# Loading a graph's adjacency matrix in bands of 1,024 target columns, with the packed codes kept in SBUF

### What does this kernel compute?

```python
h = relu(layernorm(x))
h_prime = (h @ weight.T).reshape(n, 4, 32)
alpha_src = sum(h_prime * att_src, -1)
alpha_dst = sum(h_prime * att_dst, -1)
C = alpha_src[None, :, :] + alpha_dst[:, None, :]
tau = adj.T[..., None] * exp(maximum(0.2 * C, C))
att = tau / sum(tau, axis=1)
out = x + einsum('mnh,nhf->mhf', adj.T[..., None] * att, h_prime).reshape(n, 128) + bias
```

### What was edited?

The ring becomes four buffers of 2 MB, and each holds 512 sources x 1024 targets: a row of a load is 4 KB of one row of `adj` in place of 1 KB. Eight bands of four pairs take 16 chunks each. A chunk's codes go to one of four PSUM buffers, and ScalarE copies each (128 x 256) to `codes`, a double buffer of one band each in SBUF, from which VectorE reads them. While the pairs of one band are worked on, the next band is loaded, four chunks to a slot. The last band is loaded as parts of 4, 2, 1 and 1 tiles (rows of 2 KB, 1 KB, 512 B, 512 B), three chunks in each of the four slots of the band before it and the last four in its own first slot. At most two loads in flight stay. The rest of the diff renames indices and unrolls ScalarE's loop of the first stage.

```diff
-    RING = 8
-    CHUNKS = RING // PAIR
-    CT = T // CHUNKS
+    RING = 4
+    STAGES = 4
+    BAND = 32
+    BANDS = T // WIDE
+    BP = WIDE // PAIR
+    CT = BAND // WIDE
+    CHUNKS = T // CT
+    PER_PAIR = CHUNKS // BP
+    LAST_PACKS = PER_PAIR - 1
+    LEFT = LAST_PACKS * BP
...
-        ring = sb("ring", [P, RING, CT, PAIR * P])
+        ring = sb("ring", [P, RING, BAND * P])
+        codes = sb("codes", [P, 2, WIDE, CODES])
...
-        ps_codes = psum("ps_codes", [P, 2, PAIR, CODES])
+        ps_codes = psum("ps_codes", [P, STAGES, 512])
...
+            def load(band, c):
+
+                k = c % RING
+                if isinstance(band, int):
+                    if c >= IN_FLIGHT:
+                        landed(c - IN_FLIGHT)
+                else:
+                    behind = c - IN_FLIGHT
+                    sp.wait_ge(ring_in[behind % RING], band * (16 * CHUNKS // RING) + (16 * (behind // RING) + 16))
+                at_target = band * (WIDE * P)
+                targets = slice(at_target, at_target + WIDE * P) if isinstance(band, int) else bass.ds(at_target, WIDE * P)
+                sp.dma_start(ring[:, k].rearrange("p (t m) -> p t m", m=WIDE * P),
+                             adj[c * CT * P:(c + 1) * CT * P, targets].rearrange("(t p) m -> p t m", p=P)
+                             ).then_inc(ring_in[k], 16)
...
+            with sp.Fori(1, BANDS - 1) as band:
+                for c in range(CHUNKS):
+                    sp.wait_ge(S["packed"], band * CHUNKS + (c - RING + 1))
                     waited(sp)
-                    load(i, k)
+                    load(band, c)
...
+            def pack_chunk(k, stage, wide):
+
+                halves = ring[:, k].bitcast(BF16).rearrange("p (t b m e) -> p t b m e", b=wide, m=P, e=2)
+                tiles = BAND // wide
+                for b in range(wide):
+                    for t in range(tiles):
+                        at_code = (b * tiles + t) * GPT
+                        last = pe.matmul(ps_codes[:, stage, at_code:at_code + GPT], halves[:, t, b, :, 1],
                                          pack_w[:, :], start=True, stop=True)
+                last.then_inc(S["packed"], 1)
+
+            def pack(band, c):
+
+                if not isinstance(band, int) or band * CHUNKS + c >= STAGES:
+                    pe.wait_ge(S["codes_kept"], band * CHUNKS + (c - STAGES + 1))
+                pe.wait_ge(ring_in[c % RING], band * (16 * CHUNKS // RING) + (16 * (c // RING) + 16))
+                pack_chunk(c % RING, c % STAGES, WIDE)
...
+            def slot(at, s):
+
+                for c in range(PER_PAIR):
+                    pack(at.band + 1, at.pair * PER_PAIR + c)
                     if c == 0:
-                        offsets(i, u)
-                    if c == 1 and back:
-                        sum_edges(*before_last)
+                        offsets(at)
+                    if c == 1 and (s is None or s >= 2):
+                        sum_edges(lagged(at, 2))
                 for b in range(PAIR):
-                    spread(i, u, b)
+                    spread(at, b)
...
+            def keep_codes(band, buffer, c):
+
+                if c == 0 and (not isinstance(band, int) or band >= 2):
+                    act.wait_ge(S["codes_free"], (band - 1) * BP)
+                act.wait_ge(S["packed"], band * CHUNKS + (c + 1))
+                nc.scalar.copy(codes[:, buffer, :, c * CT * GPT:(c + 1) * CT * GPT],
+                               ps_codes[:, c % STAGES, 0:STAGED].rearrange("p (b n) -> p b n", b=WIDE)
+                               ).then_inc(S["codes_kept"], 1)
...
+            def slot(at, s):
+                for c in range(PER_PAIR):
+                    keep_codes(at.band + 1, (at.buffer + 1) % 2, at.pair * PER_PAIR + c)
+                    if c == 1:
+                        if s is None or s >= 3:
+                            store(lagged(at, 3))
+                        if s is None or s >= 2:
+                            exponentials(lagged(at, 2))
+                keep_edges(at)
...
-            def find_codes(i, u, part=None):
-
-                q, n = 2 * i + u, part or 0
+            def find_codes(at, part=None):
+
+                q, n = q_of(at), part or 0
                 st = Steps(S["decode"], E_STEPS, q, n * TILE_STEPS)
-                for k in range(CHUNKS) if part is None else range(part * HALVES, (part + 1) * HALVES):
-                    dve.wait_ge(ring_used[u * CHUNKS + k], i + 1)
+                if at.band == BANDS - 1 if isinstance(at.band, int) else False:
+                    tiles = at.pair * PAIR + (PAIR if part is None else part + 1)
+                    dve.wait_ge(S["codes_kept"], (BANDS - 1) * CHUNKS + tiles * T // BAND)
+                elif at.pair == 0:
+                    dve.wait_ge(S["codes_kept"], at.band * CHUNKS + CHUNKS)
                 both = range(PAIR) if part is None else [part]
-                codes = {b: ps_codes[:, u, b, :] for b in both}
+                codes_of = {b: codes[:, at.buffer, at.pair * PAIR + b, :] for b in both}
```

More of the change, by code:

```diff
@@ L9 @@
 from contextlib import ExitStack
+from typing import NamedTuple
 import concourse.bass as bass
@@ L26 @@
 SLOPE = 0.2
+WIDE = 8
+LAST = (4, 2, 1, 1)
 PACK = 16
@@ L54, in wait @@
         engine.wait_ge(self.sem, self.base + (self.n if n is None else n))
+class Pair(NamedTuple):
+    band: object
+    buffer: int
+    pair: int
 def const_layout(n_codes):
@@ L89, in gat_kernel @@
     IN_FLIGHT = 2
+    assert BP % 2 == 0 and CHUNKS % RING == 0 and sum(LAST) == WIDE and LAST[-2:] == (1, 1)
     X_PARTS = 4
@@ L248, in keep_half, with lagged, q_of, half @@
             return copy(dst, got[:, :, ROW:EXT])
-        def lagged(i, u, lag):
-            n = u - lag
-            return i + n // 2, n % 2
+        def lagged(at, lag):
+            n = at.pair - lag
+            return Pair(at.band + n // BP, (at.buffer + n // BP) % 2, n % BP)
+        def q_of(at):
+            return at.band * BP + at.pair
+        def half(at):
+            return at.band * (BP // 2) + at.pair // 2
         def tile_blocks(part):
@@ L267, in sums_of, with last_chunks, bands @@
             return ps_edge[:, part, 0:VAL]
-        def tile_chunk(k):
-            return ring[:, k].rearrange("p t m -> p (t m)").rearrange("p (t m) -> p t m", m=P)
+        def last_chunks():
+            at = 0
+            for wide in LAST:
+                for c in range(T * wide // BAND):
+                    yield at, wide, c
+                at += wide
         def waited(engine):
             engine.sem_inc(S["waits_held"], 1)
[L277 to L285, removed]
+        def bands(engine, slot, looped):
+            for band in range(FIRST_BANDS):
+                for pair in range(BP):
+                    slot(Pair(band, band % 2, pair), band * BP + pair)
+            with engine.Fori(0, looped // 2) as i:
+                for k in range(2):
+                    for pair in range(BP):
+                        slot(Pair(2 * i + (FIRST_BANDS + k), (FIRST_BANDS + k) % 2, pair), None)
         @block.sync
@@ L308, in _ @@
             sp.sem_inc(S["halves_kept"], 1)
[L311 to L327, removed]
-                    waited(sp)
-                    load(i, k)
[L330 to L342, removed]
+            def landed(n):
+                sp.wait_ge(ring_in[n % RING], 16 * (n // RING + 1))
@@ new lines, in _ @@
+            for c in range(RING):
+                load(0, c)
+            for c in range(RING, CHUNKS):
+                sp.wait_ge(S["packed"], c - RING + 1)
+                load(0, c)
+            with sp.Fori(1, BANDS - 1) as band:
+                for c in range(CHUNKS):
+                    sp.wait_ge(S["packed"], band * CHUNKS + (c - RING + 1))
+                    waited(sp)
+                    load(band, c)
+            for n, (at_tile, wide, c) in enumerate(last_chunks(), (BANDS - 1) * CHUNKS):
+                sp.wait_ge(S["packed"], n - RING + 1)
+                landed(n - IN_FLIGHT)
+                tiles, at_target = BAND // wide, ((BANDS - 1) * WIDE + at_tile) * P
+                sp.dma_start(ring[:, n % RING].rearrange("p (t m) -> p t m", m=wide * P),
+                             adj[c * tiles * P:(c + 1) * tiles * P, at_target:at_target + wide * P]
+                             .rearrange("(t p) m -> p t m", p=P)).then_inc(ring_in[n % RING], 16)
@@ L377, in _, with gather @@
                 pool.wait_ge(rows_in[w], 16 * GROUPS // ROW_BUFFERS)
-            def gather(i, u, part=None):
-                q, n, own = 2 * i + u, part or 0, tile_blocks(part)
+            def gather(q, u, part=None):
+                n, own = part or 0, tile_blocks(part)
                 pool.wait_ge(S["idx_ready"], q + (1 + n))
@@ L427, in project @@
                 last.then_inc(S["projected"], 1)
[L429 to L442, removed]
-                                         pack_w[:, :], start=True, stop=True)
```

(214 more changed lines are left out.)

56 lines of the change are left out of this document (17 added, 39 removed).

### What did one profiled run look like?

The page is one execution under the profiler, slowest core; times in us unless marked ns, Lnnn a source line. Parts: engine busy times, 40 slices in busy tenths (PEclk is TensorE's granted clock), DMA queues, the critical chain, the costliest instruction groups (busy, mean ns, idle before and its releaser), DMA issues.

```text
span 975.5 us, 17813 instructions
## 1 busy us (share of the span) xinstructions
PE 503.8 (52%) x5897; PEld 474.4 (49%) x5897; DVE 654.8 (67%) x2282; ACT 85.5 (9%) x150; POOL 471.7 (48%) x420
## 2 busy tenths in 40 slices
PE   0553445564555555556555455555655555544543
PEld 0453334454555545556555355555555544534443
DVE  5543877766766677666567677767676667776573
ACT  1131010000000000000000000000000000000000
POOL 0363074645555444444555544444555544544563
PEclk9997557767755565575667665557566676567676
DMA  8999999999999999999999999999999999999821
GB/s 242 335 290 248 331 340 339 336 344 333 339 343 341 345 341 327 331 340 344 321 329 345 342 342 344 339 337 341 334 337 338 345 344 341 335 331 234 209 50 34
DMA packets 298392, 303.87 MB, mean 311 GB/s; under 512 B 10472, under 2 KB 290056, under 8 KB 298369
## 3 DMA queue, kind: packets, MB, share of 16 engines
q1 hardware_dynamic: 276080, 273.31, 91.3%
q0 software_dynamic: 13568, 26.08, 8.5%
q10 hardware_dynamic: 8720, 4.20, 1.5%
HBM read 299.25 MB, written 8.52 MB: 315 GB/s over the span
## 4 chain that ended last, share of the span: by engine, by line
DMA 89%; issue 3%; SPq 3%; POOL 3%; DVE 2%; PE 0%; POOLq 0%; ACT 0%; DVEq 0%
DMA ring<-in_adj 87%; POOL gathered L384 3%; DMA gathered<-node_table,src_idx 1%; SPq L296 1%; SPq L319 1%; SPq L298 0%; PE ps_edge L488 0%; SPq L306 0%; DVE top_at L759 0%; DVE top_at L748 0%; DVE codes_left L750 0%; DVE top_code L744 0%; POOLq L96 0%; DVE top_code L755 0%; PE ps_codes L442 0%
## 5 line engine op out<-in xcount | busy, mean ns | idle before, releaser
L384 POOL DMA_INDIRECT gathered<-node_table,src_idx x384 | 438.5, 1142 | 430.4 <-DVE src_idx L878 293.6
L488 PE MATMUL ps_sum<-gathered,edge_rows 128*128 128x132 f32 x744 | 161.7, 410 | 128.0 <-DVE gathered L904 128.0
L488 PEld LDWEIGHTS ps_sum<-gathered,edge_rows 128*128 128x128 f32 x744 | 155.0, 316 | 130.8 <-DVE gathered L904 130.8
L473 PE MATMUL ps_edge<-lists,of_target 128*128 128x149 f32 x768 | 175.9, 404 | 40.1 <-ACT edge_rows L599 33.9
L473 PEld LDWEIGHTS ps_edge<-lists,of_target 128*128 128x128 f32 x768 | 158.2, 280 | 49.5 <-issue 43.1
L442 PE MATMUL ps_codes<-pack_w,ring 128*128 128x8 bf16 x3968 | 121.7, 167 | 97.1 <-DMA ring<-in_adj 97.0
L442 PEld LDWEIGHTS ps_codes<-pack_w,ring 128*128 128x128 bf16 x3968 | 117.8, 101 | 107.2 <-DMA ring<-in_adj 105.0
L744 DVE MAX8 top_code<-ps_codes 128x8 f32<-128x512 f32 x64 | 41.6, 690 | 163.6 <-PE ps_codes L442 162.5
L599 ACT COPY edge_rows<-ps_edge 128x894 f32<-128x894 f32 x64 | 57.9, 904 | 547.6 <-PE ps_edge L473 547.6
L464 PE MATMUL ps_misc<-degree,const_sb 128*128 128x2 f32 (+1 forms) x66 | 19.0, 358 | 126.0 <-DVE degree L820 126.0
L464 PEld LDWEIGHTS ps_misc<-degree,const_sb 128*128 128x128 f32 x66 | 16.3, 306 | 129.0 <-DVE degree L820 122.6
(11 more groups left out here) (115 smaller groups left out, 446.0 us busy)
## 6 DMA issues: line engine op xcount, KB each, us to landing
ring<-in_adj SPq DMA_DIRECT2D x128, 2048.0 KB, 13.4
gathered<-node_table,src_idx POOLq DMA_INDIRECT x384, 2.6
out<-z_out ACTq DMA_DIRECT2D x31, 128.0 KB, 7.4
node_table<-gathered POOLq DMA_DIRECT2D x12, 264.0 KB, 9.4
node_table<-codes_left POOLq DMA_DIRECT2D x2, 264.0 KB, 9.5
node_table<-edge_rows POOLq DMA_DIRECT2D x2, 264.0 KB, 9.1
lists<-in_eye SPq DMA_DIRECT2D x4, 64.0 KB, 3.4
edge_no_sb<-in_edges SPq DMA_DIRECT2D x1, 192.0 KB, 4.4
```

The costliest lines, as they stand in the source:

```text
L384: pool.indirect_dma_start(gathered[:, u, b, 0:ROW], None, table[:, :], bass.IndirectOffsetOnAxis(src_idx[:, u, b:b + 1], 0), bounds_check= ...
L473: last = pe.matmul(ps_edge[:, e // 3, (e % 3) * LW:(e % 3 + 1) * LW], of_target[:, b, e * P:(e + 1) * P], lists[:, u, b, :], start=True, s ...
L488: last = pe.matmul(sums[:, b * VAL:(b + 1) * VAL], edge_rows[:, u, block, C_HOT:LW], gathered[:, u, block, HEADS:], start=(e == 0), stop=( ...
```

### What were the times without the change?

| | before |
|---|---|
| time, median of 3 runs | 974.65 us (967.68 to 977.09) |
| span of the profiled execution | 975.5 us |
| VectorE busy | 654.8 us (67%) |
| TensorE busy, matmul / weight load | 503.8 us / 474.4 us |
| GpSimd busy | 471.7 us (48%) |
| ScalarE busy | 85.5 us (9%) |
| moved by DMA | 303.87 MB in 298392 packets, mean 311 GB/s |
| chain that ended last | DMA 89% |

### What did the forecast say?

The prediction took loading `adj` to bound the kernel. It summed 130 us to VectorE's start, 559 for 24 slots, 127 for the next six and about 84 from pair 30's search to the end: 900 us, range 855 to 960.

### What happened to the run time?

The edit saved 6.6% of the run time.

The changed kernel takes 909.12 us (median of 4 runs, 907.84 to 910.32) against 972.69 us for the kernel before (4 runs): a ratio of 0.9341, 95% interval 0.9303 to 0.9379. It is faster by 6.6%.

A forecast was written before the change was run, and what follows sets the result against it.

The forecast's parts named there:

- That the loads bound the kernel: Whole kernel: loading `adj` sets the pace, DMA being 89% of the chain and VectorE waiting for codes in every slot.
- what longer rows give them: Slots that pack four chunks: adj packets up to four times as long cut a pair from 27.1 to 23.3 us.
- The rival that a packet's time goes by bytes alone: Load packets: no gain from length, a pair stays at 27.1 us, about 990 us in all; slower had chance 0.14.
- VectorE's start: First band: VectorE can't begin before all 33.5 MB have landed, about 130 us.
- The next 24 slots: Slots that pack four chunks: 24 x 23.3 us, 559 us in all.
- The six after them: Next six slots, before pair 30's search: VectorE at its own 21.2 us each, 127 us in all.
- From pair 30's search to the end: End of the kernel: about 84 us, where it took 89 before, less some waiting for the last loads.
- The price of the ends: Start and last band: VectorE starts at about 130 us and has whole pairs left after the load, at 21.2 us each.
- The copies by ScalarE: ScalarE's copies of the codes: all 128 lie off the path.

### Why was the prediction right?

**The main cause.** The kernel is faster because the adjacency now comes in packets of 4 KB in place of 1 KB. The cleanest pair of runs differs in that alone. With the changed kernel's chunks cut into four DMAs each, it took 909.98 us when each row was written as one run of 4 KB, and 997.95 us when it was written as four pieces of 1 KB: 88 us for the length of the packets. With the changed kernel's structure and the rows that are read back at 1 KB too, it took 1013.32 us, 103 us more than with 4 KB. Of the further 15 us, 14.5 had gone by the first search (148.64 us in place of 134.17): while the first band was loaded (50 to 140 us), rows of 1 KB ran at 305 GB/s and pieces of 1 KB at 348. The rest of the change (late start, ring of four, staging, backlog at the end) costs 1013.32 - 960.90 = 52 us with rows of 1 KB, the 960.90 being the kernel before on the same chip. So 103 - 52 make the 51 us by which 909.98 lies under 960.90. In the measurement of the change itself the difference was 63.6 us; the kernel before was 11.8 us slower there, and why stays open.

**That the loads bound the kernel, and what longer rows give them: right, as a judgement.** The prediction took 23.3 us for a pair, between 27.1 (no gain) and 21.2 (VectorE's own pace), because each packet might carry a fixed cost. No row then priced a 4 KB run, so the 23.3 was a guess between two bounds. Measured, from the fifth pair to the 25th, 23.97 us: a gain of 3.1 us where 3.8 were forecast. The busy time of the load queue, over its packets, shows the cost (share x 16 engines x span / packets, which includes time shared with the gathers). The last two columns are the traffic of all queues from 200 to 600 us and the DMA engines' share:

| kernel | mean bytes a packet | ns a packet | GB/s | share |
|---|---|---|---|---|
| before | 990 | 51.6 | 338 | 1.07 |
| bands, rows of 1 KB | 1020 | 52.6 | 342 | 1.08 |
| bands of 4 tiles, rows of 2 KB | 1784 | 82.5 | 364 | 1.04 |
| changed | 2851 | 121.9 | 386 | 1.01 |

A line through the first and the last has 37.8 ns for 1,000 bytes and 14.2 ns for the packet itself. At 1784 bytes it gives 81.6 ns, where 82.5 was measured. For 16 full engines it gives 310 GB/s at packets of 1,024 bytes, 358 at 2,048 and 388 at 4,096. The measured rates over their shares are 317, 350 and 382 (the kernels with rows of 1, 2 and 4 KB), within 3%. So a fixed part beside the bytes fits all of them, but three lengths, with gathers among them, don't fix its size: a line through the rates alone had 8 to 9 ns for it and gave 373 GB/s at 2 KB, where 364 was measured. What it consists of isn't shown.

The Trainium skill (DMA: Bandwidth & Descriptors, Why small descriptors are slow) has a fixed cost of some 3 cycles a packet, an estimated 3.5 ns at its 850 MHz. The two fits of this case have 14.2 and 8 to 9 ns, and the measurement decides. The same page's Specifications have 512 B as the least transfer for the full rate. This case disagrees: 1 KB packets moved 342 GB/s with the DMA engines full and 4 KB packets 386, and in the last loads, of 512 B rows, it was 225 (with a DMA share of 0.90).

**The rival that a packet's time goes by bytes alone: wrong.** It rested on three queues of the kernel before that moved 18.0, 19.2 and 19.6 GB/s an engine at 482, 990 and 1922 bytes a packet. These queues run at the same time through the same engines and carry different kinds of transfer (loads, gathers, rows of the table), and nearly the same rate in all three said nothing of the first queue at another length. That their times hold each other's waiting is likely, but wasn't tried. Within one queue the effect of the length is plain. When each 4 KB row was written as four 1 KB pieces, reading the same rows in the same order, the rate fell from 387 to 342 GB/s and the time rose from 909.98 to 997.95 us.

**The sum, term by term.** VectorE's start was put at about 130 us and came at 120.3: with no gathers yet, the DMA engines moved about 400 GB/s from 25 us on, and the prediction had allowed for less. The next 24 slots were put at 559 us and took 688.37 - 120.29 = 568.1. The first four of them took only 88.7 us, as the pipeline filled; at 23.97 us throughout it would have been 575. The six after them were put at VectorE's own 21.2 us each, 127 us, and took 826.85 - 688.37 = 138.5. This is the term that missed most. Four of these slots, at 21.3 to 22.1 us, are as forecast, but one took 24.9 (3.5 us of it a wait for a gather) and one 27.4 us. The longest holds the landing of the last load: its chunk landed at 809 us, and only then did TensorE spread the edges, for which VectorE waited 6.15 us. The prediction had let VectorE run free there and had not priced the 512 B rows at 225 GB/s. The kernel before had shown that price: its own last loads, in rows of 512 B, ran at 210 and 220 GB/s (900 to 910 and 910 to 920 us). From pair 30's search to the end it forecast 84 us and 79.4 were measured. The misses, -9.7, +9.1, +11.5 and -4.6, nearly cancel: 906.2 us of span against 900. That the sum came so close is in part luck.

**The price of the ends: right, and large.** The loads ended 122 us earlier, but the tail behind them grew from 45 to 97 us. With the same structure and the old 1 KB rows it was 100 us, so it belongs to the bands and not to the rate; with bands of 4 tiles it was 63 us. In the code a pair can be searched only once its whole band (or, at the end, its part) is in, and tails of 45, 63 and 97 us for units of 2, 4 and 8 tiles fit that as the cause. In the prediction's terms the ends (start, six slots, from pair 30 on) were put at 130 + 127 + 84 = 341 us and took 338. The bands of 4 tiles took 932.47 us all the same, against 909.98 for bands of 8 on that chip. Their first search came 17 us earlier. But they needed 29 us more from there to pair 30's search (736 against 707 us), with the rate at 364 GB/s and a stall of the loads at the start, and 9 us more behind it, where the last 512 B rows held them up.

**The copies by ScalarE: off the path, as forecast.** They are 375 ns each, the engine waits for TensorE before them, and ScalarE's share of the chain that ended last is 0%. The search takes VectorE 686 ns from SBUF and took 690 from PSUM.

### What carries over to other kernels?

Where a kernel is bound by its loads, count the packets and fit their time as bytes over the rate plus a fixed part, from one queue at several lengths and not across queues. Lengthen the run that is contiguous on both sides, since a long row written in short pieces is a short packet. Then price the ends on their own, because a larger unit of loading starts the consumer later and leaves it more to do after the last load; here that took back half of what the longer rows gave (52 of 103 us).

### What wasn't expected of the hardware

The last loads, in rows of 512 B, left the DMA engines partly idle. Their share was 0.90 at 225 GB/s, where it stood at 1.01 to 1.08 in the middle of every kernel (shares of queues that overlap add up to over 1). 225 / 0.90 = 250 GB/s while busy is near the line's 16 x 512 B / 33.5 ns = 244. SyncE's own instruction for such a load takes long, as the loads of the changed kernel show (line, queue, form, count: shortest/median/longest ns), first from 770 to 809 us, then from 400 to 500 us:

```profile
L377 SPq DMA_DIRECT2D ring<-in_adj x2: 5136/5738/6340, 773.9 to 787.1; - x2
```

```profile
L358 SPq DMA_DIRECT2D ring<-in_adj x16: 372/373/373, 405.4 to 494.8; - x16
```

The same 2 MB takes SyncE's queue 5 to 6 us in 4,096 rows of 512 B and 0.37 us in 512 rows of 4 KB. That this is what leaves the engines idle was not tried. Such instructions alone needn't do it: when 4 KB rows were written as pieces of 1 KB, each of the four DMAs of a chunk took 1.23 us (median, 4.9 us for 2 MB), and the engines stood at a share of 1.08. Nor does the number of rows alone make them long, as 2 MB in 2,048 rows of 1 KB took 0.37 us.

The reading side may have mattered at the start, and not later. At a packet of 1 KB, 342 GB/s came from 1 KB rows that lie 32 KB apart as well as from whole 4 KB rows, from 200 to 600 us. From 50 to 140 us, while the first band was loaded, the rows that lie apart gave 305 GB/s and the whole rows, loaded by four DMAs a chunk in place of one, 348. What made that difference, and why it ended there, is open.
